# Four buffers instead of two for the queries and skip rows that the projections save to device memory

**Trace summary.** How to read it: one execution, slowest core, us unless ns; L and a number is a source line. 1 busy time by engine, 2 the same in 40 slices (tenths; PEclk the granted TensorE clock), 3 DMA queues, 4 the chain that set the end, 5 groups by cost and what they waited for, 6 DMA issues and landing times.

```text
span 1971.1 us, 39747 instructions
## 1 busy us (share of the span) xinstructions
PE 1933.0 (98%) x14592; PEld 1501.5 (76%) x14592; DVE 1661.9 (84%) x3390; ACT 1520.3 (77%) x2073; POOL 1076.4 (55%) x707
## 2 busy tenths in 40 slices
PE   8999999999999999999899999999999999999998
PEld 3444478877999999998577877777777777787776
DVE  4999899999888888888678888888888888888886
ACT  0000167757878878876599999999999999999997
POOL 1322253344888888888655646455555555555420
PEclk9999999999999999999899999999999999999999
DMA  9988899969888888885623323223232232322300
GB/s 355 332 293 305 287 337 364 354 249 323 286 289 287 288 291 283 291 282 185 237 77 99 92 77 93 79 85 100 66 98 78 81 100 71 100 71 81 101 14 7
DMA packets 121869, 368.94 MB, mean 187 GB/s; under 512 B 10992, under 2 KB 36336, under 8 KB 121680
## 3 DMA queue, kind: packets, MB, share of 16 engines
q1 hardware_dynamic: 120816, 364.37, 54.9%
q0 software_dynamic: 720, 1.97, 0.3%
q10 hardware_dynamic: 144, 0.07, 0.0%
HBM read 355.88 MB, written 10.49 MB: 186 GB/s over the span
## 4 chain that ended last, share of the span: by engine, by line
PE 82%; DVE 9%; POOL 2%; DMA 2%; ACT 2%; issue 2%; SPq 1%; DVEq 0%; ACTq 0%; POOLq 0%
PE turned L887 22%; PE pair L870 13%; PE sums L904 12%; PE pair L666 9%; PE turned L738 5%; DVE low L1426 5%; PE pair L628 3%; PE pair L630 3%; PE pair L629 3%; PE turned L755 1%; PE turned L754 1%; PE turned L763 1%; PE sums L755 1%; PE sums L754 1%; PE sums L763 1%
## 5 line engine op out<-in xcount | busy, mean ns | idle before, releaser
L887 PE MATMUL turned<-ident,score 128*128 128x128 f32 x4096 | 524.0, 274 | 0.7 <-ACT probt L1149 0.7
L1140 ACT ACTIVATE score<-score,negmax 128x2048 f32<-128x2048 f32 x256 | 514.3, 2016 | 7.1 <-DVE negmax L1684 7.1
L887 PEld LDWEIGHTS turned<-ident,score 128*128 128x128 f32 x4096 | 472.3, 141 | 56.3 <-issue 1.7
L1149 ACT COPY probt<-turned 128x512 f32<-128x512 f32 x832 | 431.0, 601 | 28.4 <-PE turned L887 28.4
L1266 POOL TENSOR_TENSOR mix_lo<-mix,mix_hi 128x512 fp32r<-128x512 f32 x248 | 317.4, 1307 | 82.1 <-ACT mix_hi L1067 82.1
L870 PE MATMUL pair<-keys,qs 128*128 128x512 f32 x1024 | 340.6, 434 | 3.7 <-ACT keys L1128 2.5
L1671 DVE CUSTOM_DVE_ANT_0 score<-pair,mask 128x1024 f32<-128x1024 f32 x256 | 305.1, 1220 | 34.0 <-PE pair L870 32.6
L1671 DVE CUSTOM_DVE_ANT_0 score<-pair,xb 128x1024 f32<-128x1024 f32 x256 | 305.1, 1220 | 32.5 <-PE pair L870 32.3
L1312 POOL TENSOR_SCALAR mask<-rows 128x1024 bf16<-128x1024 f32 x64 | 232.4, 3631 | 86.9 <-DMA rows<-in_adj_rows 83.8
L1558 DVE SCALAR_TENSOR_TENSOR mix<-cols,dis,turned 128x256 f32<-128x256 f32 x512 | 220.0, 475 | 62.4 <-PE sums L763 31.7
L1312 POOL TENSOR_SCALAR xb<-rows 128x1024 bf16<-128x1024 f32 x64 | 232.4, 3631 | 66.6 <-DMA rows<-in_adj_rows 63.6
(11 more groups left out here) (159 smaller groups left out, 3309.5 us busy)
## 6 DMA issues: line engine op xcount, KB each, us to landing
rows<-in_adj_rows SPq DMA_DIRECT2D x256, 512.0 KB, 5.1
raw<-in_adj_cols SPq DMA_DIRECT2D x127, 1024.0 KB, 5.2
cols<-in_adj_cols SPq DMA_DIRECT2D x128, 512.0 KB, 4.5
qs<-q_dram SPq DMA_DIRECT2D x128, 64.0 KB
q_dram<-q_out SPq DMA_DIRECT2D x8, 512.0 KB, 7.4
rest_in<-rest_dram SPq DMA_DIRECT2D x16, 256.0 KB, 6.5
xa<-in_x SPq DMA_DIRECT2D x8, 256.0 KB, 10.3
keep_xt<-in_x_t SPq DMA_DIRECT2D x8, 256.0 KB, 4.8
```

The costliest lines, as they stand in the source:

```text
L887: mm = pe.transpose(turned[slot][:, m * P:(m + 1) * P], score[s % 2][:, t * P:(t + 1) * P], ident[:, :])
L1140: act.activation(score[s % 2][:, m], score[s % 2][:, m], ACT.Exp, bias=negmax3[:, s % 2:s % 2 + 1], accum_out=den3[:, h, half_, i:i + 1]). ...
L1149: act.copy(probt[:, 4 * q:4 * q + 4, i * P:(i + 1) * P], turned[bank_no[STEPS * jj + s, q] % 3][:, :].rearrange("p (m n) -> p m n", m=4))\
```

**Timings so far.**

- median of 3 runs: 1977.62 us (1977.56 to 1978.13)
- profiled execution: its own time, span: 1972.9 us, 1971.1 us
- busy share of the span: PE 98%, DVE 84%, ACT 77%, POOL 55%
- chain that ended last: PE 82%, DVE 9%, POOL 2%, DMA 2%, ACT 2%
- saves of queries: 8 of 512 KB, median 7.4 us from issue to landing
- saves of skip rows: 8 of 256 KB, median 7.4 us
- granted TensorE clock, 929.7 to 975.3 us / 978.5 to 985.0 us: 1.00 / 0.50

**Task.**

```python
x = _layernorm(x + L0(x, adj)); x = _layernorm(x + L1(x, adj)); x = _layernorm(x + L2(x, adj))
...
q = (x @ Wq + bq).reshape(n, H, C)
k = (x @ Wk + bk).reshape(n, H, C)
v = (x @ Wv + bv).reshape(n, H, C)
attn = jnp.einsum('nhc,mhc->hnm', q, k) / np.float32(np.sqrt(C))
mask = adj == 0.0
...                                  # softmax over the unmasked m: alpha
out = jnp.einsum('hnm,mhc->hnc', alpha, v)
out = jnp.transpose(out, (1, 2, 0)).reshape(n, C * H)
x_r = x @ Ws + bs
beta = jax.nn.sigmoid(jnp.concatenate([out, x_r, out - x_r], axis=-1) @ Wb)
return beta * x_r + (1.0 - beta) * out
```

**Patch.** The buffers `q_out` and `skip_out` and their semaphores are four each, where they were two. Chunk j uses buffer j % 4, and waits for the save of chunk j - 4. `k_out` keeps two. The buffers of the projections take 32 KB of each partition, where they took 20 KB; `probt`, which lies over them, has 32 KB.

```diff
--- before.py
+++ after.py
@@ -45,6 +45,7 @@
 QW = 1024
 NQ = N // QW
 HEADS, C = 4, 32
+SAVES = 4
 EPS = 1e-5
 MASKED = -1.0e30
 FLOOR = -1.0e29
@@ -223,8 +224,8 @@
         rows3 = [sb(f"rows3_{k}", [P, QW], F32, l3) for k in range(2)]
         qs = [sb(f"qs{h}", [P, HW], F32R, l3) for h in range(HEADS)]
         prep = ExitStack()
-        skip_out = [sb(f"skip_out{b}", [P, CW], F32, prep) for b in range(2)]
-        q_out = [sb(f"q_out{b}", [P, 2, CW], F32R, prep) for b in range(2)]
+        skip_out = [sb(f"skip_out{b}", [P, CW], F32, prep) for b in range(SAVES)]
+        q_out = [sb(f"q_out{b}", [P, 2, CW], F32R, prep) for b in range(SAVES)]
         k_out = [sb(f"k_out{b}", [P, 2, CW], F32R, prep) for b in range(2)]
         prep.close()
         probt = sb("probt", [P, NT, HW], F32, l3)
@@ -313,8 +314,8 @@
         pp_dve = sem("pp_dve")
         x3_saved = [sem(f"x3_saved{b}") for b in range(2)]
         x3c_in = [sem(f"x3c_in{j}") for j in range(NC)]
-        q_saved = [sem(f"q_saved{b}") for b in range(2)]
-        skip_saved = [sem(f"skip_saved{b}") for b in range(2)]
+        q_saved = [sem(f"q_saved{b}") for b in range(SAVES)]
+        skip_saved = [sem(f"skip_saved{b}") for b in range(SAVES)]
 
         q_in = [sem(f"q_in{h}") for h in range(HEADS)]
         rest_loaded = sem("rest_loaded")
@@ -450,9 +451,9 @@
         def projections_over(eng):
 
             eng.wait_ge(pp_mm, PPM * NC)
-            for b in range(2):
-                eng.wait_ge(q_saved[b], 16 * NC // 2)
-                eng.wait_ge(skip_saved[b], 16 * NC // 2)
+            for b in range(SAVES):
+                eng.wait_ge(q_saved[b], 16 * NC // SAVES)
+                eng.wait_ge(skip_saved[b], 16 * NC // SAVES)
 
         def one(ap):
             return ap.rearrange("o p n -> (o p) n")
@@ -574,7 +575,7 @@
             load_x3c(NC - 1)
 
             for j in range(NC):
-                b = j % 2
+                b = j % SAVES
                 sp.wait_ge(pp_dve, PPD * j + 3)
                 sp.dma_start(q_dram[:, :, CW * j:CW * j + CW].rearrange("w p n -> p w n"),
                              q_out[b][:, :, :].bitcast(F32)).then_inc(q_saved[b], 16)
@@ -1118,9 +1119,9 @@
                 wait(act, pp_mm, PPM * (j - 1))
                 act.wait_ge(pp_mm, PPM * j + 1)
                 act.activation(k_out[c][:, 0, :], turned[1][:, :], ACT.Identity, bias=bk[:, :]).then_inc(pp_act, 1)
-                wait(act, q_saved[c], 8 * (j - c))
+                wait(act, q_saved[j % SAVES], 16 * (j // SAVES))
                 act.wait_ge(pp_mm, PPM * j + 3)
-                act.activation(q_out[c][:, 0, :], turned[0][:, :], ACT.Identity, bias=bq[:, :]).then_inc(pp_act, 1)
+                act.activation(q_out[j % SAVES][:, 0, :], turned[0][:, :], ACT.Identity, bias=bq[:, :]).then_inc(pp_act, 1)
                 if j + 1 < NC:
                     x3t_out(j + 1)
                 for h in range(3):
@@ -1642,12 +1643,12 @@
                 plus(j, 2, sums, bias_v, xa[:, CW * j:CW * j + CW])
                 if j == 0:
                     finish2(HC - 1)
-                low_part(j, 2, turned[0], bq, q_out[b])
+                low_part(j, 2, turned[0], bq, q_out[j % SAVES])
                 for h in range(3, HEADS):
                     dve.wait_ge(pp_mm, PPM * j + 4 + h)
                     dve.tensor_copy(keys[h][:, CW * j:CW * j + CW], spread_to[h]).then_inc(pp_dve, 1)
-                wait(dve, skip_saved[b], 8 * (j - b))
-                plus(j, 8, turned[2], bias_s, skip_out[b][:, :])
+                wait(dve, skip_saved[j % SAVES], 16 * (j // SAVES))
+                plus(j, 8, turned[2], bias_s, skip_out[j % SAVES][:, :])
 
 
             dve.memset(qmax3[:, :, NQ:NQ + 1], FLOOR).then_inc(floor_set, 1)
```

**Predicted.** ScalarE's waits for query saves were taken to pace the projections, and TensorE to bound attention; 4.2 us plus 1.6 us gave a 5.8 us gain. Forecast 1971.9 us, 8 in 10 between 1969.8 and 1974.6.

**After the run.** Run time stayed within half a per cent, down by 0.16%.

The change took 0.16% off: 1975.43 us where the kernel before took 1978.14 in the same comparison, a ratio of 0.9984 with a 95% interval of 0.9978 to 0.9991. At 1978 us that is 3.2 us, between 1.8 and 4.4.

A forecast was written before the change was run, and what follows sets the result against it.

The forecast's parts named there:

- What bounds the stage: Projections: ScalarE's waits for query saves, 12.4 us in six chunks, hold up key copies and TensorE's next projection; all go.
- The gain inside the stage: Projections: 4.2 us from six chunks at 4.80 us each plus 1.6 us in the last chunk, 5.8 us in sum.
- Attention follows without a break, so the gain reaches the end: From projections into attention: TensorE, 98% busy, bounds attention, so the 5.8 us gain should reach the kernel's end.
- later landing: Projections: saves crowding the same queue land later and eat some of the gain; no size given.
- The skip buffers bring nothing: Projections: skip rows show no wait for saves, so their two extra buffers should bring nothing.
- The masks as the threat: Attention's second tile: 1.7 us mask slack; if masks land 4 to 6 us later, about 1976.5 us; within 0.2%: 0.21.
- TensorE keeps its full clock with less idle time, worth 1 us: End of projections: TensorE, at half clock from 978.5 to 985.0 us, may keep full clock and win about 1 us.

**Why the prediction was wrong.**

**The main cause.** Four buffers each shortened the projections by 5.7 us, but attention's second tile then met a wait that had been free: VectorE and ScalarE wait there until the last saves have landed, because attention's buffer `probt` lies over the save buffers. The last skip save was issued 39.9 us after the first projection matmul instead of 45.6, but took 9.1 us to land instead of 3.0, so VectorE stood for 3.7 us and 2.9 us of the 5.7 were lost. With these waits moved to the first writes of `probt` the changed kernel took 1972.19 us (ratio 0.9968 to the kernel before, 6.3 us below it; gains here are the ratio's), and from the first projection matmul to the first transposes 49.4 us instead of 52.8; the same move in the kernel before changed nothing (ratio 1.0002). From the first scores to the first transposes it took 10.00 us before, 12.86 in the changed kernel and 9.38 with the waits moved: they cost 3.5 us, and 0.6 came back from TensorE's clock (below).

**What bounds the stage: right.** The prediction took ScalarE's wait of 12.4 us for query saves as what paces the projections, with part of it hidden in slack. In the changed kernel this wait is gone.

**The gain inside the stage: right.** It forecast 5.8 us, 4.2 from chunks at 4.80 us each and 1.6 in the last one. The projections fell from 45.65 to 39.97 us, by 5.68: 4.2 up to the start of the last chunk and 1.5 in it.

**Attention follows without a break, so the gain reaches the end: wrong, and the step that failed.** The prediction read TensorE's 98% busy share, an average over the kernel, as a proof that nothing stands between the projections and attention, and priced only the masks there; of later landing it said that it "would eat some", without a price. It did not carry the landing of the last save along, though attention waits for it. That landing had to be priced like the masks: it came 49.0 us after the first projection matmul in the changed kernel (970.81 + 9.12 - 930.91), and in the kernel before at about 48.6 (975.32 + 3.0 - 929.74). It did not move with the projections. The time, 1975.43 us, came out above the forecast range of 1969.8 to 1974.6.

**The skip buffers bring nothing: wrong.** No wait for skip saves stood in the profile, because ScalarE's wait for query saves held the pace. With four query buffers and two for skip rows VectorE waited 6.6 us for skip saves, and the kernel took 1978.11 us against 1979.04 before (ratio 0.9998, 0.9989 to 1.0006). So the query buffers need the skip buffers beside them for a gain clear of noise; the skip buffers alone were not tried.

**The masks as the threat: not borne out.** The prediction feared most that attention's second tile would wait for the last mask of the adjacency. The last mask was ready at 979.75 us and the tile that reads it started its last chunk after 983.9. With the waits for the saves moved it still had 1.6 us to spare, near the 1.7 that was forecast.

**TensorE keeps its full clock with less idle time, worth 1 us: held in part, worth some 0.5 us.** In the kernel before TensorE stood idle for 2.54 us ahead of the first scores, and the clock was at half from about there on (granted 0.59 from 974.8 to 978.8 us, 0.50 after), earlier than the 978.5 us that the prediction names; its first four score matmuls took 1.94 us. In the changed kernel the idle time was 1.11 us, the clock was full through the first tile's scores, and these four took 1.15 us. It fell there later (0.50 from 981 to 987 us, after 4.4 us of idle time). With the waits for the saves moved it was full for the first 2 us from the first scores and then at half, 1.2 GHz (windows view: stretch, length, busy us of the five engines, granted clock, DMA share, GB/s):

```profile
974.50:976.50 2.00, 1.10 (x4) 0.59 (x4) 1.22 (x3) 0.00 (x0) 1.99 (x1) 1.00 1.06 398
976.50:983.80 7.30, 6.89 (x12) 3.08 (x13) 7.03 (x14) 3.37 (x3) 3.63 (x1) 0.52 0.28 105
```

From the first scores to the first transposes that kernel took 9.38 us. The kernel before took 10.00 us, and 9.88 with the waits moved, both at half clock from the first scores on. The kernel before with split query loads had the full clock for the first 6.2 us of the same stretch and took 9.32 us:

```profile
976.80:983.00 6.20, 4.01 (x12) 1.83 (x12) 5.15 (x10) 0.40 (x1) 2.64 (x1) 1.00 0.64 207
```

So the full clock was worth about half a microsecond at the first scores and next to nothing behind them. Why it fell at 976.5 us in one of these two kernels and not in the other, with the same idle time ahead of the first scores (1.11 us), stays open.

**Why the last saves landed late.** Beneath ScalarE's wait for query saves and the new wait for the last save lies one thing that the prediction did not look for. While the last saves landed in the changed kernel, only 0.13 of the 16 DMA engines were busy, as much as two. The account that fits the runs is that these two had the first query loads ahead of their part of the saves. With these eight loads cut in two so that their outermost size is 32 instead of 2, the last save landed in 5.2 us and the changed kernel took 1972.89 us. The same split in the kernel before, with two buffers each, took ScalarE's wait from 12.4 to 4.1 us and the time to 1973.47 us, 5.3 below before, where the buffers gave 3.2 as they are and 6.3 with the waits moved. With both, the waits moved and the loads split, the changed kernel took 1971.91 us, 6.7 below: the two edits take away the same wait. By the Trainium skill, "DMA: Bandwidth & Descriptors", section "Why a DMA increments its semaphore by 16 and not by 1", a transfer runs on the largest number of engines up to 16 that divides the slowest size of both sides, here 2; the share of two engines in the trace agrees. Which loads the two engines had in hand, the windows do not name; that it was the query loads rests on the split, which also doubled their number.

**What to carry to other kernels.**

When a wait for a save is removed by more buffers, follow the last save to whoever waits for it next: its landing may not move with the work, and a wait that was free takes the gain back. A wait missing from the profile says nothing about the next limit, since the slower of two paired waits hides the other. Look at the DMA share while a late transfer lands: a share of a few engines can mean a badly split transfer ahead of it, and mending that can be worth more than buffers (here 5.3 us against 3.2).

**What the runs showed of the hardware.**

- A save issued behind unevenly split loads can land late: 256 KB took 9.1 us from issue to landing in the changed kernel, 5.2 with the query loads split, and 3.0 in the kernel before, where it was issued 5.7 us later in its stage, after 2 us at a DMA share of 0.12 to 0.13.
- Eight loads of 64 KB, half a megabyte in all, cost 8.3 us of waiting for saves of 512 KB that had nothing to do with them, and that much of the wait went when they were split. The split lengthened SyncE's issue of these loads (2.4 us for the four of the third head, where the two had taken 1.1), but the query save behind them was issued in 0.4 us instead of 2.3.
- At half clock four score matmuls of TensorE took 2.37 us where VectorE needed 2.4 for the same two chunks, so half clock showed there only as waits of VectorE of about 0.2 us. It showed where VectorE had nothing else in hand: the first four took 1.94 us in the kernel before and 1.15 at full clock in the changed kernel.
